# Scores of two attentions as two 64-row products of one token tile, with key blocks of eight heads

**Trace summary.** One profiled execution on the slowest core, in us unless ns is written; L12 is line 12 of the kernel. 1 busy time (PEld: TensorE's weight loads), 2 busy tenths in 40 slices (PEclk: granted clock), 3 DMA queues, 4 the chain that ended last, 5 costly groups with the idle time before them and its releaser, 6 DMA issues.

```text
span 533.3 us, 7021 instructions
## 1 busy us (share of the span) xinstructions
PE 458.6 (86%) x2368; PEld 362.7 (68%) x2368; DVE 330.2 (62%) x844; ACT 242.5 (45%) x508; POOL 241.1 (45%) x197
## 2 busy tenths in 40 slices
PE   2785699999999879955989988879998999788797
PEld 1674478888778557743767677757785689646696
DVE  5687766554664286875653649876764700599943
ACT  1363555667676547511234332115544458244442
POOL 2396756778777632313557458134430000234420
PEclk9588789999999989965889998999997999889989
DMA  8500000000000190000000000030000000000001
GB/s 359 216 1 0 0 2 1 2 0 2 0 2 0 29 426 21 1 1 1 1 1 1 1 1 0 1 110 0 1 0 2 0 1 1 0 1 1 1 0 41
DMA packets 2195, 16.39 MB, mean 31 GB/s; under 512 B 368, under 2 KB 1008, under 8 KB 1264
## 3 DMA queue, kind: packets, MB, share of 16 engines
q1 hardware_dynamic: 2160, 15.94, 7.5%
HBM read 15.42 MB, written 0.52 MB: 30 GB/s over the span
## 4 chain that ended last, share of the span: by engine, by line
PE 45%; DVE 23%; POOL 18%; issue 9%; ACT 3%; DMA 1%; POOLq 0%; DVEq 0%; ACTq 0%
POOL rounded_scores L411 10%; POOL rounded_probsT L411 5%; PE banks L737 5%; PE banks L774 3%; PE banks L744 3%; DVE ln_h L1443 3%; PE banks L876 2%; PE banks L877 2%; PE banks L878 2%; DVE ln_stats L1427 2%; DVE smax L1664 2%; PE banks L1080 2%; PE banks L977 2%; PE banks L985 2%; PE banks L934 2%
## 5 line engine op out<-in xcount | busy, mean ns | idle before, releaser
L364 POOL TENSOR_TENSOR ln_rstd<-ln_var_eps,half_neg 128x2 f32<-128x2 f32 x32 | 22.6, 707 | 136.8 <-DVE ln_var_eps L1432 136.6
L1614 DVE TENSOR_TENSOR scores<-region,banks 128x512 f32<-128x512 f32 x64 | 43.8, 686 | 49.2 <-POOL rounded_scores L411 23.6
L411 POOL TENSOR_TENSOR rounded_scores<-scores,rounded_probsT 128x512 fp32r<-128x512 f32 x43 | 56.0, 1302 | 17.5 <-ACT rounded_probsT L1302 17.5
L1295 ACT ACTIVATE region<-banks 128x512 f32<-128x512 f32 x68 | 40.7, 598 | 39.5 <-PE banks L668 35.1
L1229 ACT ACTIVATE scores<-scores 128x512 f32<-128x512 f32 x48 | 30.3, 630 | 53.6 <-DVE scores L1665 30.5
L744 PEld LDWEIGHTS banks<-in_first,scores 128*128 128x128 f32 x192 | 25.0, 150 | 34.5 <-issue 17.1
L1302 ACT CAST rounded_probsT<-scores 128x512 fp32r<-128x512 f32 x64 | 39.2, 613 | 6.1 <-DVE scores L1614 6.1
L744 PE MATMUL banks<-in_first,scores 128*128 128x128 f32 x192 | 31.8, 292 | 9.4 <-ACT scores L1229 5.5
L1461 DVE SCALAR_TENSOR_TENSOR in_first<-banks,tanh_gain,in_first 128x256 f32<-128x256 f32 x32 | 15.2, 474 | 39.7 <-PE banks L1005 30.7
L1331 ACT CAST rounded_probsT<-scores 128x512 fp32r<-128x512 f32 x32 | 19.8, 620 | 42.9 <-PE banks L878 26.2
L436 POOL TENSOR_TENSOR rounded_scores<-scores,rounded_probsT 128x512 fp32r<-128x512 f32 x21 | 27.0, 1288 | 19.1 <-ACT rounded_probsT L1331 17.3
(11 more groups left out here) (291 smaller groups left out, 1228.7 us busy)
## 6 DMA issues: line engine op xcount, KB each, us to landing
in_moe0a<-p_moe0a SPq DMA_DIRECT2D x1, 2176.0 KB, 11.9
in_moe0b<-p_moe0b SPq DMA_DIRECT2D x1, 2176.0 KB, 16.6
w_high<-p_mixw SPq DMA_DIRECT2D x1, 2080.0 KB, 7.7
in_moe0a<-p_moe2a SPq DMA_DIRECT2D x1, 2048.0 KB, 12.2
in_moe0b<-p_moe2b SPq DMA_DIRECT2D x1, 2048.0 KB, 17.7
w_high<-p_gqa SPq DMA_DIRECT2D x1, 1408.0 KB, 5.8
in_first<-p_first SPq DMA_DIRECT2D x1, 1228.0 KB, 5.3
in_attn<-p_attn SPq DMA_DIRECT2D x1, 993.0 KB, 7.2
```

The costliest lines, as they stand in the source:

```text
L411: tt(Hlo[i % 3], mid[:, i % 2, :], Hhi[i % 3].bitcast(F32), ALU.subtract).then_inc(sig["h_lo"], 1)
L1295: A(H1[:, i % 2, :], PS[:, 6 + i % 2, :], ACT.Gelu_apprx_tanh).then_inc(sig["h1"], 1)
L1614: tt(Hg[:, i % 2, :], H1[:, i % 2, :], PS[:, 4 + i % 2, :], ALU.mult).then_inc(sig["hg"], 1)
```

**Timings so far.**

- median of three runs (lowest to highest): 538.02 us (535.86 to 538.63)
- the profiled execution: its own time, and its span: 535.08 us, 533.3 us
- TensorE products, weight loads: 458.6 us (86%), 362.7 us (68%)
- VectorE, ScalarE, GpSimd: 330.2 us (62%), 242.5 us (45%), 241.1 us (45%)
- mean granted clock of TensorE: 0.91 of full speed
- stage 2's scores run from, to: 185.2 us, 222.3 us
- stage 4's scores run from, to: 350.7 us, 388.2 us

**Computes.**

```python
# B, T, C = 4, 256, 128; H = 16 heads of D = 8; 64 keys per batch; xattn 1 and 2 are "attention 2" and "attention 4"
x = x + tanh(g_xattn[0]) * L0_xattn(layernorm(x), ctx);  x = x + tanh(g_ffn[0]) * L0_moe(layernorm(x))
x = x + tanh(g_xattn[1]) * L1_xattn(layernorm(x), ctx);  x = x + tanh(g_ffn[1]) * L1_mixture(layernorm(x))
x = x + tanh(g_xattn[2]) * L2_xattn(layernorm(x), ctx, mask);  x = x + tanh(g_ffn[2]) * L2_moe(layernorm(x))
x = x + tanh(g_xattn[3]) * L3_xattn(layernorm(x), ctx);  x = x + tanh(g_ffn[3]) * L3_mlp(layernorm(x))

def L1_xattn(query, kv_source):            # L2_xattn is the same with a mask added to the scores
    q = (query @ w_q.T).reshape(B, T, 16, 8)
    k = (kv_source @ w_k.T).reshape(B, 64, 16, 8)
    v = (kv_source @ w_v.T).reshape(B, 64, 16, 8)
    attn = softmax(einsum('bqhd,bkhd->bhqk', q, k) * 8 ** -0.5)
    return einsum('bhqk,bkhd->bqhd', attn, v).reshape(B, T, 128) @ w_o.T
```

**Change tried.** The key blocks get eight heads' columns (512) in place of sixteen (1,024): rows 0 to 63 hold heads 0 to 7, and rows 64 to 127 hold heads 8 to 15 in the same columns. A new mask `near` makes them. The two units of a tile are issued together, each as a product over 64 rows into its own bank, after the wait for the second unit's bank. With `GH = 8` both loops of `tile_scores` run as: R = 64, N = 512, one value of `a`, and r = 0 and 64. Stage 6 keeps its form.

```diff
--- before.py
+++ after.py
@@ -19,6 +19,7 @@
 EPS = 1e-5
 BIG = 1e30
 
+GH = 8
 E0, K0, HID0, CAP0 = 64, 6, 64, 48
 SH0 = 256
 E1, D1 = 16, 64
@@ -34,7 +35,7 @@
               ("headmask", H), ("gain", 8)],
     "attn": [("wp0", C), ("router0", E0), ("ebias0", E0), ("earlier", P), ("half64", E0), ("ctx2", B * 2 * KEYS),
              ("wq2", C), ("wk2", C), ("wv2", C), ("wo2", C), ("wq4", C), ("wk4", C), ("wv4", C), ("wo4", C),
-             ("parity", 2)],
+             ("parity", 2), ("near", GH)],
     "moe0a": [("w1_0", (E0 * HID0 + SH0))],
     "moe0b": [("w2_0", (E0 * HID0 + SH0) // P * C)],
     "mix": [("half32", E1), ("sim", E1), ("gates", E1), ("causal", T)],
@@ -95,7 +96,7 @@
         X = w("x").rearrange("p (t c) -> p t c", c=C)
         ident = w("ident")
         row0 = w("rows0").rearrange("p (k c) -> p k c", c=C)
-        hm = w("headmask")
+        hm, near = w("headmask"), w("near")
         ones = sb("ones", [P, P])
         half_neg = sb("half_neg", [P, E1])
 
@@ -368,9 +369,9 @@
                 k = s // 4
                 pool.wait_ge(sig["kT_set"], 1)
                 for b in range(B):
-                    a = kT[:, k, b * KEYS:(b + 1) * KEYS].unsqueeze(1).broadcast_to([P, H, KEYS])
-                    tt(heads(kblk[s][:, b, :], KEYS), a, hm.unsqueeze(2).broadcast_to([P, H, KEYS]), ALU.mult)\
-                        .then_inc(sig["kblk_set"], 1)
+                    a = kT[:, k, b * KEYS:(b + 1) * KEYS].unsqueeze(1).broadcast_to([P, GH, KEYS])
+                    tt(heads(kblk[s][:, b, 0:GH * KEYS], KEYS), a, near.unsqueeze(2).broadcast_to([P, GH, KEYS]),
+                       ALU.mult).then_inc(sig["kblk_set"], 1)
 
             def cast_ints():
 
@@ -732,10 +733,22 @@
 
                 if u >= n:
                     pe.wait_ge(sig["PT_set"], v - n + 1)
-                lh = hT[:, t * P:(t + 1) * P] if s == 6 else qT[:, t * P:(t + 1) * P]
-                mat = A6 if s == 6 else kblk[s]
-                mm(bank(ubank(s, u)), lh, mat[:, t // 2, k * 512:(k + 1) * 512], start=True, stop=True)\
-                    .then_inc(sig["sc_mm"], 1)
+                mm(bank(ubank(s, u)), hT[:, t * P:(t + 1) * P], A6[:, t // 2, k * 512:(k + 1) * 512],
+                   start=True, stop=True).then_inc(sig["sc_mm"], 1)
+
+            def tile_scores(s, t):
+
+                n = len(UBANK[s])
+                if 2 * t >= n:
+                    pe.wait_ge(sig["PT_set"], UBASE[s] + 2 * t + 2 - n)
+                R, N = GH * D, GH * KEYS
+                for a in range(0, 512, N):
+                    for k in range(2):
+                        r = k * 64 + a * R // N
+                        m = mm(bank(ubank(s, 2 * t + k))[:, a:a + N], qT[r:r + R, t * P:(t + 1) * P],
+                               kblk[s][r:r + R, t // 2, 0:N], start=True, stop=True)
+                        if a + N == 512:
+                            m.then_inc(sig["sc_mm"], 1)
 
             def unit_transpose(s, u):
                 v = UBASE[s] + u
@@ -756,7 +769,8 @@
                         if i % 4 == 0:
                             pe.wait_ge(sig["kblk_set"], k * B + i // 4 + 1)
                             pe.wait_ge(sig["q_set"], k * B + i // 4 + 1)
-                        unit_scores(s, i)
+                        if i % 2 == 0:
+                            tile_scores(s, i // 2)
                     if lag <= i < UNITS + lag:
                         unit_transpose(s, i - lag)
                     if lag + 1 <= i < UNITS + lag + 1:
@@ -1970,6 +1984,7 @@
         "wp0": f["L0_xattn_Wp"].T,
         "rows0": first_rows([f["L0_xattn_bq"], f["L0_xattn_bk"], f["L0_xattn_bv"], f["L0_xattn_bp"], f["L2_ffn_br"]]),
         "ident": np.eye(P, dtype=np.float32), "headmask": (p[:, None] // D == np.arange(H)).astype(np.float32),
+        "near": (p[:, None] // D % GH == np.arange(GH)).astype(np.float32),
         "gain": np.concatenate([rows(f["g_xattn"]), rows(f["g_ffn"])], axis=1),
         "router0": f["L0_ffn_router_weight"].T, "ebias0": rows(f["L0_ffn_expert_bias"]),
         "earlier": (p[:, None] < p).astype(np.float32), "half64": (p[:, None] % E0 == np.arange(E0)).astype(np.float32),
```

**Forecast.** TensorE was taken to bound the steady stretch of both attentions, VectorE the stretches at either end. The terms -2.4 + 1.7 + 2.1 - 0.5 = +0.9 us gave about 539.0 us, range 534.0 to 543.0.

**Outcome.** The edit cost 3.9% of the run time.

| | before | after |
|---|---|---|
| median (lowest to highest), four runs each | 538.33 us (535.86 to 538.64) | 563.63 us (556.69 to 572.75) |
| the profiled execution: its own time, its span | 535.08 us, 533.3 us | 560.67 us, 558.9 us |
| mean granted clock of TensorE | 0.91 | 0.869 |
| TensorE products, busy | 458.6 us | 475.3 us |
| VectorE, ScalarE, GpSimd, busy | 330.2, 242.5, 241.1 us | 325.8, 242.8, 234.4 us |

The kernel became slower: the ratio is 1.0386, 95% interval 1.0311 to 1.0461. (The ratio leaves out the two slowest of the four runs after, 566.59 and 572.75 us at mean clocks of 0.843 and 0.827, against 0.862 and 0.869 in the other two, so it is smaller than that of the two medians.) The forecast was 539.0 us. All of the loss lies in the two attentions and in what follows each of them, 13 us and 13 us.

What follows compares the result with a forecast made beforehand.

Steps and rivals of the forecast that it cites:

- TensorE sets the pace in the steady stretch of both attentions: Steady stretch of both attentions: scores, transposes and probability products take 2.19 us a unit, 4.38 us a token tile.
- Two 64-row products overlap: Score products of a tile: full overlap saves about 0.9 us a tile; a start at the first's second pass, 0.43 us.
- A pair cannot follow its predecessor sooner than scores, VectorE, exponential and copy allow: Both attentions, four banks: 3.75 us pair to pair in the second, 6.1 at its cast, 4.81 in the fourth.
- 2.4 us saved on four pairs of the second attention: Second attention: pairs 3.75 us apart, under 4.38, save some 0.6 us on each of about four pairs.
- 1.7 lost at its cast: Second attention: the 2.81 us cast makes one loop 6.1 us, 1.7 above 4.38.
- 2.1 lost in the fourth attention: Fourth attention: GpSimd's subtraction makes the loop 4.81 us, 0.43 above 4.38, on about five pairs, +2.1 us.
- 0.5 saved elsewhere: Pairs with queries between them, in either attention, may give 0.5 us.
- strongest way to the other side: Both attentions: the loop does not bind, 0.86 us saved on some nine pairs, 7.7 us, giving 530.3; chance of faster 0.22.
- The halved key blocks on GpSimd: Key blocks built on GpSimd: they halve, but nothing on the path waits for them.

**Why the prediction was wrong.**

The prediction was 539.0 us, no change within half a per cent, with a range of 534 to 543. Measured were 563.6 us against 538.3, a ratio of 1.039 (1.031 to 1.046).

The main cause is TensorE's granted clock. Before the change TensorE spent 96 us of the run at its half level (1.2 GHz), after it 147 us. During the scores of the second attention the clock was at the half level for 33 us instead of 3, during those of the fourth for 20 instead of 3. All work of TensorE takes twice as long there, value products included (1.52 us for 0.80), and a token tile of the second attention took 7.5 to 8.6 us at that level where it had taken 4.38. The scores of the two attentions grew by 13.8 us. Another 12.6 us were lost behind them, where the half level grew from about 46 to 60 us although the change edits nothing there. The profiled spans differ by 25.6 us.

Point by point:

- TensorE sets the pace in the steady stretch of both attentions, 4.38 us a tile: right for the kernel before, and it is what makes a fall of the clock so dear.
- Two 64-row products overlap, and a tile saves about 0.9 us or half of that: they do overlap fully, and at full clock the pair took 1.09 to 1.15 us against 1.90, about 0.8 us less. The transposes behind it gave 0.16 us of that back (0.60 us for 0.44), so a tile saves about 0.65 us, between the two cases. At the half level the pair took 2.0 to 2.1 us, more than the two full products had at full clock.
- A pair cannot follow its predecessor sooner than scores, VectorE, exponential and copy allow: right in mechanism and in size where the first of two pairs ran at full clock. It was 6.06 us for 6.1 expected at ScalarE's cast, and 4.86 for 4.81 in the fourth attention.
- The step that failed is the sum: it took every term (2.4 us saved on four pairs of the second attention, 1.7 lost at its cast, 2.1 lost in the fourth attention, 0.5 saved elsewhere) at full clock, as if the change left the clock alone, and so put the cost of the clock at nothing. The 2.4 us are the clearest: pairs were to follow each other after 3.75 us in place of 4.38, and in the second attention's chain of waits they stood 5.82 to 8.56 us apart. The trace before did show that the clock was at stake in these stretches: it reads 0.98 and 0.85 in the first two windows of 10 us of the second attention, and it fell to the half level at its start, for about 3 us. The prediction's strongest way to the other side was a gain, and a loss through the clock was not among its rivals.
- The halved key blocks on GpSimd are worth nothing: no run here tests them alone; the second attention's scores began at 184.5 us, before the change at 185.4.

Which part of the change moved the clock? Each one lowers it by itself. With 64-row products issued singly, in the order and with the waits of before, the kernel took 610.3 us (ratio 1.130, 1.124 to 1.137), with TensorE shown busy without a gap from 204 to 234 us and the clock at 0.50 all that time: the form of the product, without any added wait, keeps the clock down once it has fallen. With full products issued in pairs the kernel took 553 to 562 us at mean clocks of 0.878 to 0.887, against 0.902 to 0.920 in the kernel before. Here the clock comes back as before, but in the second attention a wait of a pair opens a hole in which it falls again. Loosening that wait by another order on ScalarE took the full-product pairs to 542 to 555 us and the 64-row pairs only to 553 to 561, with 46 us at the half level during the second attention's scores against 3.4. So the wait is not what keeps the changed kernel's clock down there; the 64-row form is. In the fourth attention these two runs had the same 10.2 us at the half level, so there the form did not hold it down. The overlap gives time back at either level: at the half level a pair took 2.01 us and a single 64-row product 2.00. That, and the shorter half level (147 us for 225), is how the changed kernel, at 563.6 us, stays near full-product pairs with the same waits (561.9) and far below single 64-row products (610.3).

Open stays how the loss divides between the two parts in the changed kernel, as they feed each other: the clock falls in a hole, and the form keeps it down. Open is also the loss behind the scores: with full-product pairs and the wait loosened, the scores took as long as before, yet the profiled run was 17 us longer, nearly all of it behind the scores and above all behind the fourth attention's, where the half level lasted about 32 us instead of 12. And open is what of the 64-row products keeps the clock down. Issuing every pair twice, with the same result, brought it back sooner in both stretches of the second attention (0.73 instead of 0.50, and 0.86 instead of 0.55, over 10 us each) but not in the fourth, and took 565.5 us.

**What to carry to other kernels.**

A product that is mostly zeros can still pay for itself: it takes TensorE's time, but in this kernel the clock came back within 3 us of such products, and with half their rows it stayed down for 12 us and more in the second attention. Before taking work off TensorE in a stretch that it bounds, read the granted clock of that stretch in short windows, and price the rival in which all of TensorE's work there doubles. And when two units are issued together, look at what the later bank's wait stands behind on every engine: here one copy stood behind an exponential and a 2.81 us cast.

**What the runs showed of the hardware.**

- Two 64-row products in different halves of the array and in different banks overlap fully, float32 with its two records each included: the pair took 1.09 us for four records, where two full products took 1.90, and at the half level 2.01 us, where a single 64-row product took 2.00. The Trainium skill, "TensorE: Matmul & The Clock Gate", Part 3 (packing small matmuls), says that products whose rows lie in different row groups run concurrently; by this pair the trace agrees.
- Busy is not enough for the clock. With single 64-row products TensorE was shown busy for 30.0 of 30 us at a granted clock of 0.50, where the kernel before, in the same three windows, read 1.00, 1.00 and 0.86. It is not the 64-row form alone either: in a run with full products TensorE was shown busy for 10.00 of 10 us with transposes, value products and others on all 128 rows, at 0.50. The same page of the Trainium skill, Part 1, says that the clock gate follows how busy the array has recently been, and in its closing table advises keeping TensorE continuously busy for full throughput. Read as the busy time of the profile, this does not hold here, and the measurement decides: what the engine is doing counts as well as that it is busy.
- The half level can cover much of a run: with single 64-row products it covered 225 us of a 605.0 us span, against 96 of 533.3 us before.
- The mean granted clock of a whole run separates the kernels, too: 0.902 to 0.920 before, 0.827 to 0.869 after the change, 0.793 to 0.814 with single 64-row products.
